# Graph layer on one core: 50 edge tiles read raw x rows gathered during the table stage, and ScalarE stores the table

## The chip, the cores and the metric

One core of one Trainium2 chip runs the kernel. The metric is the device time of the program in microseconds. The engines are TensorE (PE; its weight loads PEld), VectorE (DVE), ScalarE (ACT), GpSimd (POOL) and SyncE (SP). A queue name such as SPq is that engine's instruction stream issuing DMAs.

## The reference

One layer of message passing with a residual, on 6250 nodes of 256 values and 206250 edges of 128 values:

```python
h = np.maximum(layernorm(x), 0.0)              # rows of 256, eps 1e-5
node_t = h @ W_node + b_node                   # 6250 x 256
edge_t = edge_attr @ W_edge + b_edge           # 206250 x 256
messages = node_t[src] * edge_t
aggregated = segment_sum(messages, dst, 6250)  # dst is sorted
out = x + aggregated @ W_out + b_out
```

All is float32. `src` is random in 0..6249; `dst` is sorted, so edges that end at one node stand next to each other.

## The kernel before

Nodes come in 49 tiles of 128 rows, taken as 24 pairs and one single (`v` = 0..24), and x is loaded in 13 chunks of 4 tiles (`c`). Edges come in 1616 tiles of 128, the last of them padding. Four tiles are a quad (403 with edges), four quads a turn (`i`, 101 turns), four turns a block (`b`, 25 blocks and a last turn of 3 quads).

**Table stage.** All of x lies in SBUF (`x_sb`). For each chunk VectorE takes mean and variance (`moments`, L386, and `scales`, L400, which writes `nmr`), ScalarE normalises and clips (`normalise`, L311), TensorE transposes (`turn_h`, L611), ScalarE copies the transposed tiles out of PSUM (`copy_hT`, L322), TensorE multiplies by W_node (`node_product`, L621), and VectorE adds the bias into one of four `msg` buffers (`copy_nodes`, L410). SyncE waits for each `node_copied` and issues the store of that pair to the DRAM tensor `node_table` (L207). The x loads from chunk 4 on, the index columns `dst_i` and `src_all` (808 KB each), biases, weights and the first edge features are issued in the same SyncE stream, between those waits.

GpSimd sets constants, clears the whole aggregate `aggT` (L262), then waits for `dst_i` and `base_all`, casts both to float (L266, L268) and subtracts them into `rel` (L270). It then waits for all table stores. VectorE computes four checks on `rel` (L445 to L460) at the end of this stage. They set a flag for the case in which an edge falls outside its window; with this input that path isn't taken.

**Main stage.** Per tile GpSimd issues one indirect DMA (L283) that gathers 128 rows of 1 KB from `node_table`, by indices that VectorE copied into `src_stage` (L491), into one of 16 tile buffers (`gathered`: two halves s, each 8 tiles). Ahead of every fourth gather it waits (`msg_ready`) for the product that read these buffers 16 tiles before. Per pair of tiles: ScalarE seeds a PSUM bank with the edge bias (L349), TensorE adds the edge product (`edge_product`, L646), VectorE multiplies it by the gathered rows (`multiply`, L471, op on L479), TensorE sums the messages by destination with a one-hot matrix (`sum_pair`, L657), and per quad VectorE makes the one-hot (L466) and adds the sums into `aggT` at a position read from `base_all` (`flush`, L482). Edge features come in by SyncE, 512 KB per 8 tiles (L229).

From block 2 on each block also finishes one pair of output tiles: ScalarE copies a piece of `aggT` (L363), TensorE multiplies by W_out (L703), VectorE adds x and bias (`add_x`, L509), and ScalarE issues the store (L367). The order on each engine is written out by hand; all waits are semaphores. GpSimd's loop turns once per turn (16 gathers). VectorE's, TensorE's and ScalarE's block loops hold two or three copies of the turn, the inner ones as loops of their own.

Behind the last turn the last output pair and the last single tile are finished (L380, L603 to L607, L728) and stored by SyncE.

## Time and profile before

| | |
|---|---|
| program, median of 3 runs | 2112.82 us (2111.24 to 2117.42) |
| the profiled execution | 2117.98 us, of it span 2116.2 us |
| PE busy | 1712.4 us (81%) |
| PEld busy | 1491.2 us (70%) |
| DVE busy | 911.2 us (43%) |
| ACT busy | 531.1 us (25%) |
| POOL busy | 1545.3 us (73%) |
| gathers, `L283` | 1612, mean 947 ns |
| mean granted TensorE clock | 0.94 of full speed (2.4 GHz) |
| DMA | 340 MB, 161 GB/s over the span |

The span runs from the first instruction to the last; the program's own time is a little longer. Busy shares are averages over both stages. A busy share says how long an engine worked and not whether something waited for it, so the table doesn't name the bound: for that one reads what ended each engine's idle time, and how evenly its instructions follow each other.

The page's table of transfers gives the sizes: each x load is 512 KB, each table store 256 KB, each edge load 512 KB, each output store 256 KB.

### The profile page before, as it was taken

How to read it: one execution, taken by the hardware profiler on the slowest of the kernel's cores; microseconds unless marked ns; L12 is line 12 of the kernel's file. 1: busy time of each engine (PE TensorE's matmuls, PEld its weight loads, DVE VectorE, ACT ScalarE, POOL GpSimd, SP SyncE). 2: the span in 40 equal slices, each digit the busy share in tenths (PEclk: the TensorE clock that was granted, in tenths of full speed). 3: DMA queues.
4: the chain of work that ended last, by engine and by line, in shares of the span. 5: the costliest groups of instructions: out<-in, count | busy, mean ns of one | idle time of the engine just before them, and what ended most of it. 6: DMA issues, size and time to landing. Idle time of an engine off the chain costs nothing.

```text
span 2116.2 us, 36423 instructions
## 1 busy us (share of the span) xinstructions
PE 1712.4 (81%) x10171; PEld 1491.2 (70%) x10171; DVE 911.2 (43%) x2030; ACT 531.1 (25%) x920; POOL 1545.3 (73%) x1625
## 2 busy tenths in 40 slices
PE   7887887887887887887887878878878878878787
PEld 6666776676776776776776767767767767767676
DVE  6543444444444444444444444444444444434443
ACT  5322222222222222222222222222222222222221
POOL 3377777777777777777777777777777777777774
PEclk9999899999999999999999999999999998999998
DMA  6555555555555555555555555555555555555553
GB/s 224 170 156 156 153 164 160 166 157 160 160 163 160 159 161 162 159 155 158 170 155 166 162 155 159 169 155 159 159 164 159 160 165 159 159 159 165 159 155 113
DMA packets 123610, 340.05 MB, mean 161 GB/s; under 512 B 30196, under 2 KB 44360, under 8 KB 123592
## 3 DMA queue, kind: packets, MB, share of 16 engines
q0 software_dynamic: 77376, 211.39, 35.3%
q1 hardware_dynamic: 39960, 122.42, 16.5%
q10 hardware_dynamic: 6256, 6.03, 0.8%
q8 instruction: 7, 0.11, 0.0%
q14 instruction: 11, 0.09, 0.0%
HBM read 326.92 MB, written 12.80 MB: 161 GB/s over the span
## 4 chain that ended last, share of the span: by engine, by line
POOL 44%; issue 28%; DMA 16%; PE 5%; DVE 4%; DVEq 2%; POOLq 1%; ACT 0%; ACTq 0%
POOL gathered L283 44%; DMA gathered<-node_table,src_stage 16%; DVE msg L479 3%; PE ps_E L627 2%; PE ps_A L667 1%; DVEq L484 1%; PE ps_E L653 1%; PE ps_E L617 1%; DMA x_sb<-in_x 1%; POOLq L288 0%; DVE src_stage L491 0%; PE ps_B L685 0%; DVEq L478 0%; DVE aggT L487 0%; DMA node_table<-msg 0%
## 5 line engine op out<-in xcount | busy, mean ns | idle before, releaser
L283 POOL DMA_INDIRECT gathered<-node_table,src_stage x1612 | 1527.3, 947 | 526.3 <-issue 446.9
L667 PEld LDWEIGHTS ps_A<-sel,msg 128*128 128x128 f32 x6448 | 881.7, 203 | 534.2 <-issue 436.8
L667 PE MATMUL ps_A<-sel,msg 128*128 128x80 f32 x6448 | 900.0, 286 | 383.4 <-DVE msg L479 382.3
L479 DVE TENSOR_TENSOR msg<-ps_E,gathered 128x512 f32<-128x512 f32 x806 | 553.8, 687 | 967.8 <-DMA gathered<-node_table,src_stage 901.7
L653 PE MATMUL ps_E<-we_sb,e_sb 128*128 128x256 f32 x3224 | 913.7, 408 | 0.6 <-issue 0.6
L349 ACT COPY ps_E<-bias 128x512 f32<-128x512 f32 x802 | 472.9, 590 | 1528.2 <-DVE msg L479 1528.2
L653 PEld LDWEIGHTS ps_E<-we_sb,e_sb 128*128 128x128 f32 x3224 | 584.8, 202 | 51.5 <-issue 1.3
L466 DVE TENSOR_TENSOR sel<-ps_I,rel 128x320 f32<-128x320 f32 x403 | 193.9, 481 | 34.8 <-ACT aT_sb L363 33.9
L487 DVE TENSOR_TENSOR aggT<-aggT,ps_A 128x160 f32 x403 | 129.6, 322 | 161.6 <-issue 105.8
L685 PE MATMUL ps_B<-wo_sb,aT_sb 128*128 128x256 f32 x192 | 53.0, 425 | 2.0 <-ACT aT_sb L381 2.0
L627 PE MATMUL ps_E<-wn_sb,hT_sb 128*128 128x256 f32 x196 | 50.7, 405 | 0.0
L685 PEld LDWEIGHTS ps_B<-wo_sb,aT_sb 128*128 128x128 f32 x192 | 39.8, 219 | 7.6 <-ACT aT_sb L381 2.2
L627 PEld LDWEIGHTS ps_E<-wn_sb,hT_sb 128*128 128x128 f32 x196 | 37.5, 202 | 5.3
L491 DVE COPY src_stage<-src_all 128x8 int32 (+1 forms) x200 | 36.4, 182 | 0.0
L318 ACT ACTIVATE gathered<-x_sb,nmr,rstd 128x256 f32<-128x256 f32 x49 | 26.5, 589 | 16.4 <-DVE nmr L406 16.3
L617 PE MATMUL ps_E<-ident,gathered 128*128 128x128 f32 x98 | 16.6, 297 | 12.2 <-ACT gathered L318 12.0
L617 PEld LDWEIGHTS ps_E<-ident,gathered 128*128 128x128 f32 x98 | 12.2, 151 | 18.4 <-issue 9.0
L415 DVE TENSOR_TENSOR msg<-ps_E,bias 128x512 f32<-128x512 f32 (+1 forms) x25 | 16.7, 668 | 18.9 <-PE ps_E L627 18.9
L392 DVE BATCH_NORM_STATS2 stat<-x_sb 128x6 f32<-128x256 f32 x49 | 17.3, 413 | 7.6 <-DMA x_sb<-in_x 7.6
L266 POOL CAST dst_f<-dst_i 128x1616 f32<-128x1616 int32 x1 | 1.5, 1530 | 24.8 <-DMA dst_i<-in_dst 24.8
L510 DVE TENSOR_TENSOR out_sb<-ps_B,x_sb 128x512 f32<-128x512 f32 x24 | 16.4, 683 | 4.1 <-PE ps_B L685 4.1
L514 DVE TENSOR_TENSOR x_sb<-x_sb,bias 128x512 f32 (+1 forms) x23 | 15.9, 691 | 0.0
(50 smaller groups left out, 84.5 us busy)
## 6 DMA issues: line engine op xcount, KB each, us to landing
e_sb<-in_edge SPq DMA_DIRECT2D x202, 512.0 KB
gathered<-node_table,src_stage POOLq DMA_INDIRECT x1612
x_sb<-in_x SPq DMA_DIRECT2D x12, 512.0 KB, 4.2
node_table<-msg SPq DMA_DIRECT2D x24, 256.0 KB, 3.3
out<-out_sb ACTq DMA_DIRECT2D x23, 256.0 KB, 2.8
dst_i<-in_dst SPq DMA_DIRECT2D x1, 808.0 KB, 6.7
src_all<-in_src SPq DMA_DIRECT2D x1, 808.0 KB, 6.4
wn_sb<-in_w_node SPq DMA_DIRECT2D x1, 256.0 KB, 4.8
```

The costliest lines, as they stand in the source:

```text
L283: pool.indirect_dma_start(out=gathered[0:TE, s, j, :], out_offset=None, in_=node_table, in_offset=bass.IndirectOffsetOnAxis(ap=src_stage[0 ...
L318: last = nc.scalar.activation(h_sb[:, v % 2, t, :], xt(2 * v + t), ACT.Relu, bias=nmr[:, z, col:col + 1], scale=rstd[:, z, col:col + 1])
L349: nc.scalar.copy(ps_E[j % 4][0:TE], bias2[0:TE, 1, :, :]).then_inc(seeded, 1)
L466: nc.vector.tensor_tensor(sel[:, u % 2, :, :], ps_I[:, 0:WIN].unsqueeze(1).to_broadcast([P, 4, WIN]), rel[:, bass.ds(16 * i + 4 * u, 4)].u ...
L479: nc.vector.tensor_tensor(msg[0:TE, q, :, :], ps_E[q][0:TE], gathered[0:TE, s, 2 * q:2 * q + 2, :], ALU.mult).then_inc(msg_ready, 1)
L487: nc.vector.tensor_tensor(aggT[:, :, bass.ds(at, WIN)], aggT[:, :, bass.ds(at, WIN)], ps_A[u % 2][:, :, 0:WIN], ALU.add).then_inc(flushed, 1)
L491: nc.vector.tensor_copy(src_stage[:, s, :], src_all[:, bass.ds(16 * i + 16 + 8 * s, 8)]).then_inc(idx_staged, 1)
L617: last = nc.tensor.transpose(ps_T[v % 2][:, 2 * t + h, :], h_sb[:, v % 2, t, h * P:(h + 1) * P], ident[:])
L627: last = nc.tensor.matmul(ps_E[v % 2][:, t, :], hT_sb[:, v % 2, 2 * t + h, :], wn_sb[:, h, :], start=(h == 0), stop=(h == H - 1))
L653: last = nc.tensor.matmul(ps_E[j % 4][0:TE, t, :], e_sb[:, (j // 4) % 2, c * TE:(c + 1) * TE], we_sb[:], start=False, stop=True, skip_grou ...
L667: last = nc.tensor.matmul(ps_A[u % 2][:, h, 0:WIN], msg[0:TE, j % 4, t, h * P:(h + 1) * P], sel[0:TE, u % 2, 2 * r + t, :], start=(r == 0 ...
L685: last = nc.tensor.matmul(sums[:, t * D:(t + 1) * D], turned(h, t), wo_sb[:, h, :], start=(h == 0), stop=(h == H - 1))
```

## The change

1. *Raw rows.* In each of the 25 blocks, tiles 62 and 63 are no longer gathered from `node_table`. Their x rows are gathered from the input x into a new buffer `raw` (50 tiles, 50 KB per partition) by 50 indirect DMAs which GpSimd issues during the table stage. Their indices come in a new small input `src_raw`. During its block, each pair goes through the same steps as a table pair: statistics, scales (VectorE), root, normalise (ScalarE), transpose, copy, product with W_node (TensorE, ScalarE), bias (VectorE, `raw_rows`), and the block's last `multiply` reads it from `raw`.
2. *Space.* x is no longer kept: a ring of 4 chunks (`x_ring`) is loaded by SyncE, each load waiting for `h_ready` of the chunk four before. Each block loads its two x tiles again (`x_res`), the last three come as `x_last`.
3. *Stores.* The table stores are issued by ScalarE (`store_nodes`), in its step v that of pair v - 2, behind `copy_hT(v)` and `normalise(v + 2)`. Table and x are laid out so that a partition holds consecutive rows: a store writes runs of 2 KB instead of 1 KB.
4. *Preparation.* GpSimd clears 2048 of 13312 columns of `aggT`; VectorE clears 3072, and ScalarE copies zeros over the other 8192 behind the table stage. The casts of `dst` and `base` go to ScalarE, the subtraction `rel` to VectorE; the first 256 columns ahead of the main stage, the others in turn 2, with the checks (`find_far`). The flags are set after turn 4, the bias of the last tiles is added after turn 6.
5. *Loops.* GpSimd's loop turns once per block (62 gathers); the other engines' block loops are written with all four turns in the body. Indices for a turn are copied four turns ahead, 16 columns at once.

```diff
             load_x(0)
             load_x(1)
...
-            for v in range(NPAIR):
-                sp.wait_ge(node_copied, v + 1)
-                sp.dma_start(rows_of(node_table, 2 * v, 2), msg[:, v % 4, :, :]).then_inc(node_stored[v % 4], 16)
-                if v % 2 == 0 and v // 2 + 4 < NQ:
-                    load_x(v // 2 + 4)
-                if v == 7:
-                    sp.dma_start(dst_i[:], dst).then_inc(dst_loaded, 16)
+            for c in range(4, NQ):
+                load_x(c)
+                if c == 6:
+                    sp.dma_start(dst_i[:, 0:NCUT], dst[:, 0:NCUT]).then_inc(dst_loaded, 16)
+                    sp.dma_start(src_all[:, 0:NCUT], src[:, 0:NCUT]).then_inc(idx_loaded, 16)
...
-            pool.memset(aggT[:], 0.0).then_inc(agg_zero, 1)
-
-            pool.wait_ge(consts_set, 3)
-            pool.wait_ge(dst_loaded, 16)
-            pool.tensor_copy(dst_f[:], dst_i[:]).then_inc(idx_cast, 1)
...
+            pool.memset(agg_flat[:, 0:ZP], 0.0).then_inc(agg_zero, 1)
+            pool.wait_ge(raw_idx_loaded, 16)
+            for r in range(RAW):
+                pool.indirect_dma_start(out=raw[:, r, :], out_offset=None, in_=x,
+                                        in_offset=bass.IndirectOffsetOnAxis(ap=src_early[:, r:r + 1], axis=0)
+                                        ).then_inc(raw_landed, 16)
             for z in range(4):
                 pool.wait_ge(node_stored[z], 16 * stores_in(z))
...
+            def gather_block(b):
+                for c in range(4):
+                    pool.wait_ge(idx_staged, 4 * b + c + 1)
+                    gather(b, c, 0)
+                    gather(b, c, 1, 6 if c == 3 else 8)
+            gather_block(0)
+            with pool.Fori(1, NBLK) as b:
+                gather_block(b)
...
+            def store_nodes(v):
+                n = tiles_in(v)
+                act.wait_ge(node_copied, v + 1)
+                act.dma_start(table_cols[:, 2 * v:2 * v + n, :], msg[:, v % 4, 0:n, :]).then_inc(node_stored[v % 4], 16)
...
                 if v + 2 <= NPAIR:
                     normalise(v + 2)
+                if v >= 2:
+                    store_nodes(v - 2)
+            store_nodes(NPAIR - 1)
+            store_nodes(NPAIR)
...
+            act.wait_ge(agg_zero, 2)
+            for z in range(4):
+                nc.scalar.copy(agg_flat[:, ZD + z * ZA:ZD + (z + 1) * ZA], agg_flat[:, 0:ZA]).then_inc(agg_zero, 1)
+            act.wait_ge(dst_loaded, 32)
+            nc.scalar.copy(dst_f[:, NCUT:], dst_i[:, NCUT:]).then_inc(idx_cast, 1)
...
+                            at = (c, 2 * u + r)
+                            if at == (0, 0):
+                                raw_statistics(b)
+                            if at == (0, 4):
+                                raw_scales(b)
+                            if at == (0, 7) and done:
+                                dve.wait_ge(aT_ready, b - 1)
+                            if at == (2, 1):
+                                raw_rows(b)
+                            if at == (2, 3) and done:
+                                bias_x(b)
+                            if at == (3, 2) and done:
+                                finish_block(b)
+                    if turns == 4:
+                        stage_indices(b, c)
+                    if isinstance(b, int) and (b, c) == (0, 2):
+                        find_far()
...
+            def edge_block(b):
+                for c in range(4):
+                    for j in range(8):
+                        edge_product(4 * b + c, j + 2)
+                        sum_pair(4 * b + c, j)
+                        if (c, j) == (1, 2):
+                            raw_turn(b)
+                        if (c, j) == (1, 6):
+                            raw_product(b)
+                        if (c, j) == (2, 5) and not (isinstance(b, int) and b < 2):
+                            block_product(b)
```

## Rows read from the trace of the kernel before

**Rows 1.** Waits, whole run: engine, line, releaser: us in total, times, longest.
```profile
POOL gathered L283 <- issue: 446.9, 1467, 0.3
POOL gathered L283 <- DMA node_table<-msg: 35.5, 1, 35.5
POOL dst_f L266 <- DMA dst_i<-in_dst: 24.8, 1, 24.8
POOL gathered L283 <- DVE src_stage L491: 23.2, 76, 0.3
```

**Rows 2.** Timeline of GpSimd: start us, us, instruction; first, third and last gather.
```profile
79.17 1.52 POOL L283 DMA_INDIRECT gathered<-node_table,src_stage  x1 [35.53 <-DMA node_table<-msg]
82.26 1.29 POOL L283 DMA_INDIRECT gathered<-node_table,src_stage  x1 [0.30 <-issue]
...
2096.36 0.95 POOL L283 DMA_INDIRECT gathered<-node_table,src_stage  x1 [0.30 <-issue]
```

**Rows 3.** Timeline of one half turn: its first gather and its two products.
```profile
1040.13 0.94 POOL L283 DMA_INDIRECT gathered<-node_table,src_stage  x1 [0.30 <-issue]
...
1048.18 0.69 DVE L479 TENSOR_TENSOR msg<-ps_E,gathered 128x512 f32<-128x512 f32 x1 [1.30 <-DMA gathered<-node_table,src_stage]
...
1049.65 0.68 DVE L479 TENSOR_TENSOR msg<-ps_E,gathered 128x512 f32<-128x512 f32 x1
```

**Rows 4.** Timeline of TensorE: edge products of two pairs in succession.
```profile
1050.78 1.07 PE L653 MATMUL ps_E<-we_sb,e_sb 128*128 128x256 f32 x4
...
1052.54 1.07 PE L653 MATMUL ps_E<-we_sb,e_sb 128*128 128x256 f32 x4
```

**Rows 5.** Windows: stretch, length, busy us, granted clock, DMA share, GB/s.
```profile
20.00:30.00 10.00, 9.95 (x53) 8.14 (x52) 6.46 (x25) 7.31 (x17) 0.00 (x0) 1.00 0.68 211
1010.00:1012.50 2.50, 2.50 (x21) 2.37 (x19) 0.69 (x2) 0.59 (x1) 1.89 (x2) 1.00 0.35 105
1600.00:2000.00 400.00, 327.22 (x1959) 286.41 (x1959) 170.43 (x370) 96.68 (x166) 302.58 (x320) 0.94 0.53 161
```

**Rows 6.** Timeline of the table stage: GpSimd's subtraction, VectorE and ScalarE.
```profile
40.59 3.06 POOL L270 TENSOR_TENSOR rel<-dst_f,base_f 128x1616 f32<-128x1616 f32 x1
40.71 2.95 DVE L406 SCALAR_TENSOR_TENSOR nmr<-mv,rstd 128x4 f32<-128x4 f32 x1
...
54.69 1.09 ACT L318 ACTIVATE gathered<-x_sb,nmr,rstd 128x256 f32<-128x256 f32 x2 [1.05 <-DVE nmr L406]
...
59.15 0.16 DVE L406 SCALAR_TENSOR_TENSOR nmr<-mv,rstd 128x4 f32<-128x4 f32 x1
59.34 1.09 ACT L318 ACTIVATE gathered<-x_sb,nmr,rstd 128x256 f32<-128x256 f32 x2 [1.05 <-DVE nmr L406]
...
66.10 0.43 DVE L392 BATCH_NORM_STATS2 stat<-x_sb 128x6 f32<-128x256 f32 x1 [2.13 <-DMA x_sb<-in_x]
```

**Rows 7.** By tile: ScalarE's output stores (ns); the table stores' landing times.
```profile
L367 ACTq DMA_DIRECT2D out<-out_sb x23: 382/382/457, 325.3 to 2086.5; - x23
...
DMA to landing us min/median/max: 2.1/3.3/7.9
```

**Rows 8.** Groups by line and form: count | busy us, mean ns | idle before.
```profile
L349 ACT COPY ps_E<-bias 128x512 f32<-128x512 f32 x802 | 472.9, 590 | 1528.2 <-DVE msg L479 1528.2
L627 PE MATMUL ps_E<-wn_sb,hT_sb 128*128 128x256 f32 x196 | 50.7, 405 | 0.0
L617 PE MATMUL ps_E<-ident,gathered 128*128 128x128 f32 x98 | 16.6, 297 | 12.2 <-ACT gathered L318 12.0
L262 POOL MEMSET aggT<- 128x13312 f32 x1 | 11.2, 11182 | 0.0
L447 DVE TENSOR_TENSOR dst_i<-dst_i,rel 128x1616 f32<-128x1616 f32 x1 | 1.8, 1841 | 0.0
```

**Rows 9.** The page's part 3, the instruction queues: packets, MB, share.
```profile
q8 instruction: 7, 0.11, 0.0%
q14 instruction: 11, 0.09, 0.0%
```

More of the change, by code:

```diff
@@ L230, in load_edges, with edge_block @@
                              edge[bass.ds(g, 1), :, :].rearrange("a k e -> k a e")).then_inc(e_loaded[s], 16)
-            with sp.Fori(1, IT) as i:
-                load_edges(i, 0)
-                load_edges(i, 1)
+            def edge_block(b, first=0):
+                for c in range(first, 4):
+                    load_edges(4 * b + c, 0)
+                    load_edges(4 * b + c, 1)
+                    if c == 0 and not (isinstance(b, int) and b < 2):
+                        sp.wait_ge(out_ready, b - 1)
+                        sp.dma_start(x_res, rows_of(x, 2 * b - 4, 2)).then_inc(x_res_loaded, 16)
+            edge_block(0, 1)
+            edge_block(1)
+            with sp.Fori(2, NBLK) as b:
+                edge_block(b)
+            load_edges(IT - 1, 0)
+            load_edges(IT - 1, 1)
             sp.wait_ge(flag_ready, 1)
@@ L349, in seed, with raw_roots, raw_normalise, raw_copy_hT @@
                 nc.scalar.copy(ps_E[j % 4][0:TE], bias2[0:TE, 1, :, :]).then_inc(seeded, 1)
-            def seeds(lo, hi):
-                with act.Fori(lo, hi) as i:
-                    for j in range(8):
-                        seed(i, j)
-            for m in range(4):
-                act.wait_ge(bank_open, m + 1)
-                nc.scalar.copy(ps_E[m][0:TE], bias2[0:TE, 1, :, :]).then_inc(seeded, 1)
-            seeds(0, 8)
-            with act.Fori(2, NBLK) as b:
-                seeds(b * 4, b * 4 + 1)
+            def raw_roots(b):
+                act.wait_ge(raw_moments, b + 1)
+                nc.scalar.activation(raw_root[:], raw_mv[:, :, 1], ACT.Sqrt, bias=eps_col[:, 0:1]).then_inc(raw_rooted, 1)
+            def raw_normalise(b):
+                act.wait_ge(raw_scaled, b + 1)
+                if not (isinstance(b, int) and b == 0):
+                    act.wait_ge(raw_turned, b)
+                for t in range(2):
+                    last = nc.scalar.activation(raw_h[:, t, :], raw[:, bass.ds(2 * b + t, 1), :].rearrange("p a d -> p (a d)"),
+                                                ACT.Relu, bias=raw_shift[:, t:t + 1], scale=raw_scale[:, t:t + 1])
+                last.then_inc(raw_h_ready, 1)
+            def raw_copy_hT(b):
+                act.wait_ge(raw_turned, b + 1)
+                nc.scalar.copy(hT_sb[:, 0, :, :], ps_B[:].rearrange("p (a n) -> p a n", a=4)).then_inc(raw_hT_ready, 1)
+            def copy_aT(b):
                 act.wait_ge(flushed, 16 * b + 4)
@@ L687, in out_product, with raw_turn @@
                 return last
-            pe.wait_ge(weights_loaded, 32)
+            def raw_turn(b):
+                pe.wait_ge(raw_h_ready, b + 1)
+                if not (isinstance(b, int) and b < 2):
+                    pe.wait_ge(out_ready, b - 1)
+                for t in range(2):
+                    for h in range(H):
+                        last = nc.tensor.transpose(ps_B[:, (2 * t + h) * P:(2 * t + h + 1) * P],
+                                                   raw_h[:, t, h * P:(h + 1) * P], ident[:])
+                last.then_inc(raw_turned, 1)
@@ L757 @@
     nt = -(-n // 128)
-    x_tiles = np.zeros((nt * 128, d), x.dtype)
-    x_tiles[:n] = x
-    x_tiles = x_tiles.reshape(nt, 128, d).transpose(1, 0, 2).reshape(128, nt * d)
+    x_rows = np.zeros((nt * 128, d), x.dtype)
+    x_rows[:n] = x
+    blocks = (tiles - 16) // 64
+    src_cols = by_tile(src, 64 * (blocks + 1), 0)
+    src_raw = src_cols.reshape(128, blocks + 1, 64)[:, :blocks, 62:64].reshape(128, 2 * blocks)
     edge = np.zeros((tiles * TE, k), edge_attr.dtype)
```

373 lines of the change are left out of this document (241 added, 132 removed).

## The prediction

> **What bounds the kernel now.** I read the waits first. GpSimd issues the 1612 gathers, and in the main stage each is preceded by the same 0.3 us, whoever is named as releaser: 1467 times "issue", 76 times VectorE's index copy, never longer than 0.3 us. The real waits are two: 24.8 us for `dst_i` and 35.5 us for the last store of the node table [rows 1], both ahead of the first gather. So after the table GpSimd never stands still. The timeline gives the pace: first gather at 79.17 us, last at 2096.36 us, 1611 steps in 2017.2 us, 1.252 us each [rows 2]. The span is 79.2 us of table building, 2017 us of gathers, and 19.8 us from the last gather to the end of the span (2116.2 us). The program's time was 2118.0 us, 1.8 us more.
>
> How loose is everything else? A half turn is four tiles, about 5.0 us of GpSimd. Its first gather is issued at 1040.13, its two products start at 1048.18 and 1049.65 and the second ends at 1050.33 [rows 3]. The same buffers are asked for 16 gathers (20.0 us) after 1040.13, so VectorE is 9.8 us early. TensorE, when not kept waiting, starts the next pair of tiles 1.76 us after the last (1050.78 and 1052.54) [rows 4]; 32 pairs of a block are 56.3 us of the 80 us that GpSimd takes for 64 gathers. Its granted clock over 400 us was 0.94 of 2.4 GHz [rows 5]. GpSimd alone is the bound.
>
> **The change part by part.**
> 1. *50 gathers leave the main stage.* Two of each block's 64 tiles are read from `raw`, in all 25 blocks. 50 x 1.252 = 62.6 us less between the first and the last table gather [rows 2]. GpSimd's loop now turns once per 62 gathers; the turn cost nothing visible before, so nothing is gained.
>
> 2. *The 50 raw gathers* are issued while GpSimd was idle (both waits of [rows 1]). They start when the shortened memset is done: 2048 of 13312 columns of 11.18 us, 1.7 us, so at about 4.5 us [rows 8]. 50 x 1.25 = 62.6 us takes them to about 67 us, and the last lands some 4 us later, ahead of 79 us. Cover: 8 us; beyond that each microsecond counts fully. Two gathers that ran beside VectorE's big passes took 1.52 and 1.29 us instead of 0.95 [rows 2]; if all 50 took 0.57 us more, they would end at 96 us, the upper bound of this term.
>
> 3. *The table stage* (first table gather at 79.2 us). (a) GpSimd's `rel` subtraction (3.06 us at 40.59) goes to VectorE, behind the stage. While it ran, VectorE's `nmr` took 2.95 us instead of the 0.16 us of 59.15: 2.8 us were lost. Of the x loads, one kept VectorE waiting 2.1 us at 66.1 [rows 6]; they no longer stand in SyncE's queue behind the waits for `node_copied`, nor behind two 808 KB index loads. At best -4.9 us, at worst 0; I take -4.9, since both causes are gone. (b) ScalarE issues the stores: 0.38 us each [rows 7], right behind `normalise` and ahead of the next `copy_hT`, for which TensorE is waiting. Two pairs take 4.65 us (54.69 to 59.34) [rows 6] and contain one such place on the closed chain nmr, normalise, transpose, product, copy. Between 0 (it is issued while the 0.59 us activation still runs) and 12 x 0.38 = 4.6 us; I take 1.5. The store goes out two steps later than today, and `copy_nodes` wants its buffer back four pairs (9.3 us) after the last copy into it, some 6.5 us after the issue; landings took 3.3 us in the median, 7.9 at most [rows 7], so this is hidden until the queues fill. (c) One small index load ahead of the first x load: 0.4 us. (d) *DMA.* Building the table used 0.68 of the 16 engines (20 to 30 us), the gathers alone 0.35 (1010 to 1012.5 us) [rows 5]. Together 1.03: the rings are just full. 3% of 62 us is 2 us; with e_sb and the weights I take 3. Below, 0, because stores become 2 KB runs instead of 1 KB and 1.4 MB of index columns move behind the stage. Above: none of the raw traffic overlaps, 50 x 1.25 x 0.35 = 22 us. Sum of (a) to (d): 0. The table gathers start at 79 us again, between 74.7 and 101.
>
> 4. *Behind the table.* Before its seeds ScalarE copies zeros (4 x 2048 columns) and casts 1360 columns. At 0.59 us per 512 columns [rows 8] that is 9.4 + 1.6 = 11 us. Their reader is the fifth pair, 18 us after the first gather, and it starts before the gathers do: hidden; without that cover up to 11 us of the 9.8 us slack would be gone, still about 1 us for GpSimd. VectorE's `find_far` (five passes of up to 1.84 us and some small ones [rows 8], about 10 us) ran beside the first gathers and now stands in turn 2, with all products queued behind it, and behind them TensorE and GpSimd's buffer waits. The slack is 9.8 us, and 2.5 us less at a block's end, where only two gathers fill a half turn. Between 0 and 5 us, once; I take 2, since the idle time of VectorE takes part of it.
>
> 5. *Per block:* TensorE gets 4 transposes and 4 products. Per pair of tiles they were 16.6/24.5 = 0.7 us and 50.7/24.5 = 2.1 us [rows 8], so 2.8 us; with the output product it has 61 us of 77.5 us. VectorE gets about 3 us, ScalarE about 2 us, SyncE one 256 KB load. All lies beside GpSimd's gathers: 0 us, while the buffers' slack stands.
>
> 6. *The tail* is unchanged, 19.8 us.
>
> A rule of the Trainium skill speaks against parts 2 and 4. The page "SBUF — State Buffer", section "SBUF: two separate sides", says that VectorE and GpSimd share a port pair as an exclusive lock, and that a VectorE instruction in a two-port mode keeps GpSimd from writing DMA descriptors. By that rule, the raw gathers, which now run beside the table's VectorE work, would lengthen. The rows agree for two gathers beside large SBUF passes; what they say of 50 beside short ones is the bound of part 2.
>
> Sum against the profiled execution: 2118.0 - 62.6 + 0 + 2.0 = 2057.4 us. That execution lies 5.2 us above the median of the three runs (2112.8), whose highest is 2117.4. On the median's scale the sum is 2052.2; I take 2055, between the two.
>
> **The rivals.**
> *The table is late.* With the rings at 1.03, or gathers lengthened by VectorE, x loads and stores land later, `copy_nodes` and `moments` wait, TensorE's clock falls in the gaps, and the table gathers start at 85 to 101 us. For: the sum of the shares. Against: it is over by 3% only, and x is loaded four chunks ahead. Time 2118.0 - 62.6 + 6 to 22 + 2 = 2063 to 2079, up to 2082 with `find_far` at its 5 us.
>
> *Longer loop bodies reload code on GpSimd (ends slower).* The loop holds 62 gathers instead of 16, VectorE's and TensorE's four turns instead of one. In the whole run the two instruction queues moved 7 and 11 packets, 0.2 MB [rows 9]: today's loops reload nothing. If GpSimd's body no longer stays loaded, each of 24 turns of the loop waits for a transfer. The nearest row is a landing, 3.3 us in the median and 7.9 at most [rows 7]: 24 x 3.3 = 79 us, hence 2118.0 - 62.6 + 79 + 2 = 2136 us. It decides from 2.6 us per turn. Against: outer loops of four turns exist today on TensorE, and of three on VectorE, without reloads. On VectorE or TensorE the same wait is inside the slack.
> The Trainium skill has this rule: the page "Runtime: NRT & Kernel Launch", section "Instruction fetch mechanics", says that a taken branch whose target lies outside a small window of code pages stops the engine until the page is fetched. By that rule, this rival happens if the body of 62 gathers is longer than the window; no row here shows a body that long.
>
> *TensorE or the chain through VectorE becomes the bound.* Work per block 61 us at full clock: it decides when the mean granted clock falls under 61/77.5 = 0.79; at 0.76 the whole gain is gone (2118), and between lies 2080 to 2118. For: raw steps add two crossings between ScalarE, VectorE and TensorE per block. Against: 0.94 in the row, and more steady work should not lower it.
>
> *The change doesn't do what it says*, the 50 gathers still standing ahead of the table's first: then 62 us come back and the time is 2118. They wait for nothing but their indices; I count this with the late table, at its end.
>
> **How the numbers follow.** Forecast (parts 1 to 6 within their inner bounds, 2046 to 2062): 0.70. Late table: 0.17. Code reload on GpSimd: 0.07, of it 0.05 slower, 0.01 same, 0.01 faster. Another bound: 0.06, of it 0.03 faster, 0.02 same, 0.01 slower. Faster by over 0.3% (about what a measurement of this kernel can tell from no change): 0.70 + 0.17 + 0.01 + 0.03 = 0.91; same 0.03; slower 0.06. Range: below, the table at its best and no `find_far` stall, 2118.0 - 62.6 - 4.5 = 2050.9, on the median's scale 2046; above, the late table's end, 2082. It leaves out 0.13 and what the forecast misses at its edges.
>
> **What would show it.** Right: table gathers x1562 at 1.25 us apart, the last 1954 us after the first; raw gathers over by 70 us; 19.8 us behind the last gather; VectorE's `nmr` at 0.16 us throughout. The table term: the start of the first table gather against 79.2, and whether `copy_nodes` waits for `node_stored`. `find_far`: one gap of GpSimd over 0.3 us near 130 us. Wrong: gaps at each 77.5 us on GpSimd with more instruction packets (code), gaps with VectorE's product as releaser (chain), raw gathers longer than 1 us or ending behind 79 us.

## The result and the profile after

The changed kernel takes 2056.24 us in the median of four runs (2055.11 to 2059.4), the kernel before 2113.33 beside it (2111.24 to 2117.42). The ratio is 0.973, with a 95% interval of 0.9711 to 0.9749. The profiled execution of after took 2055.11 us with a span of 2053.3 us, both at a mean granted clock of 0.94. The forecast of 2055 held, but not each of its terms did.

The page of after, its instruction queues (packets, MB, share) and the groups of gathers, against the table of before and [rows 9]:

```profile
q14 instruction: 120, 0.98, 0.1%
q8 instruction: 13, 0.21, 0.0%
...
L326 POOL DMA_INDIRECT gathered<-node_table,src_stage x1562 | 1485.4, 951 | 483.8 <-issue 413.9
...
L313 POOL DMA_INDIRECT raw<-in_x,src_early x50 | 47.4, 949 | 15.1 <-issue 15.1
```

The gathers keep their mean (951 against 947 ns). One line is new in kind: 120 packets on an instruction queue that carried 11.

The waits of after, as in [rows 1]: engine, line, releaser, us in total, times, longest.

```profile
DVE msg L614 <- DMA gathered<-node_table,src_stage: 583.0, 273, 6.9
POOL gathered L326 <- issue: 413.9, 1359, 0.3
DVE sel L591 <- issue: 127.1, 21, 6.6
POOL gathered L326 <- DVE msg L614: 61.5, 202, 0.3
POOL gathered L326 <- DMA node_table<-msg: 8.3, 1, 8.3
DVE msg L517 <- DMA node_table<-msg: 3.1, 4, 1.1
```

GpSimd waits once, 8.3 us for the last table store (35.5 us before); every other gather follows its predecessor by 0.3 us. VectorE, in contrast, stands still 21 times for some 6 us with no releaser.

The timeline of GpSimd, as in [rows 2]: start us, us, instruction.

```profile
4.48 1.10 POOL L313 DMA_INDIRECT raw<-in_x,src_early  x1 [0.17 <-issue]
...
65.89 0.95 POOL L313 DMA_INDIRECT raw<-in_x,src_early  x1 [0.30 <-issue]
75.14 0.94 POOL L326 DMA_INDIRECT gathered<-node_table,src_stage  x1 [8.31 <-DMA node_table<-msg]
...
2035.03 0.94 POOL L326 DMA_INDIRECT gathered<-node_table,src_stage  x1 [0.30 <-issue]
```

With [rows 2] this splits the 62.9 us between the two spans:

| stretch | before | after | difference |
|---|---|---|---|
| start to first table gather | 79.17 | 75.14 | -4.0 |
| first to last table gather | 2017.19 | 1959.89 | -57.3 |
| last gather to the end | 19.8 | 18.3 | -1.6 |

The middle row is the 62.6 us of 50 gathers, less 5.3 us that came back. They came back here (timeline of both engines in turn 2, `find_far` on VectorE beside GpSimd's gathers):

```profile
140.05 1.57 DVE L540 TENSOR_TENSOR rel<-dst_f,base_f 128x1360 f32<-128x1360 f32 x1
140.13 2.64 POOL L326 DMA_INDIRECT gathered<-node_table,src_stage  x1 [0.30 <-DVE msg L614]
141.65 1.00 DVE L552 TENSOR_SCALAR dst_i<-rel 128x1616 f32<-128x1616 f32 x1
142.69 1.84 DVE L554 TENSOR_TENSOR dst_i<-dst_i,rel 128x1616 f32<-128x1616 f32 x1
143.08 2.27 POOL L326 DMA_INDIRECT gathered<-node_table,src_stage  x1 [0.30 <-issue]
144.57 1.84 DVE L556 SCALAR_TENSOR_TENSOR dst_i<-dst_f,dst_i 128x1616 f32<-128x1616 f32 x1
145.66 1.57 POOL L326 DMA_INDIRECT gathered<-node_table,src_stage  x1 [0.30 <-issue]
146.44 1.84 DVE L559 TENSOR_REDUCE farmax<-dst_i 128x1 f32<-128x1616 f32 x1
147.53 0.95 POOL L326 DMA_INDIRECT gathered<-node_table,src_stage  x1 [0.30 <-issue]
...
1142.36 0.68 DVE L654 TENSOR_TENSOR x_ring<-x_ring,bias 128x512 f32<-128x512 f32 x1
1142.50 1.36 POOL L326 DMA_INDIRECT gathered<-node_table,src_stage  x1 [0.30 <-DVE msg L614]
```

No gather waits longer than 0.3 us, but three of them last 2.64, 2.27 and 1.57 us instead of 0.95: 3.6 us. Fifteen more, spread over the run, take about 1.3 us: fourteen as the last row does beside VectorE's `bias_x`, one beside the bias of the last tiles, 5.2 us together. Before, eight were long: two beside the checks [rows 2], 0.9 us, and six beside the same addition of the bias to x (L514), 2.2 us. That is 5.7 us more in all, enough for the 5.3 of the table.

The rows also say which passes lengthen a gather. All eighteen gathers began their work beside a VectorE pass that reads two SBUF operands, and seventeen of them ended 0.82 us (0.83 once) after that pass, whatever its length: 144.53 and 145.35, 146.41 and 147.23, 1143.04 and 1143.86. The gather at 147.53 began beside a pass just as long, 1.84 us, that reads one SBUF operand (L559), and took 0.95. So did the gathers beside `multiply` and the one-hot, which read one operand from PSUM and one from SBUF. The one exception is the first, which ended 1.15 us after the pass it began beside, and 0.12 us after the pass of 1.00 us that followed (L552, one SBUF operand).

The windows of after, as in [rows 5], with the landing times of the table stores (3.3 us in the median in [rows 7]):

```profile
20.00:30.00 10.00, 9.95 (x54) 8.10 (x53) 6.54 (x24) 7.32 (x16) 7.56 (x9) 1.00 0.96 317
30.00:40.00 10.00, 9.10 (x49) 7.38 (x47) 6.42 (x24) 6.46 (x14) 7.56 (x9) 1.00 0.99 356
...
1600.00:2000.00 400.00, 342.00 (x2089) 303.40 (x2087) 183.26 (x395) 108.28 (x189) 302.76 (x319) 0.94 0.53 165
...
DMA to landing us min/median/max: 3.1/5.4/7.2
```

The DMA engines are full between 10 and 70 us (0.93 to 0.99), and a store lands 2 us later, yet TensorE loses little (9.10 of 10 us in the worst of these windows). The main stage has the clock of before with more TensorE work in it (342 against 327 us of 400).

### The profile page after: what moved, and what is told of

Its sections match the earlier page's. It is cut to its first block, busy times and chain, and to the rows that moved or that the text cites. A ratio compares the mean times of both kernels' runs of the same rounds, so it can differ in the third digit from the quotient of the medians.

```text
span 2053.3 us, 35845 instructions
## 1 busy us (share of the span) xinstructions
PE 1736.3 (85%) x10471; PEld 1535.3 (75%) x10471; DVE 948.9 (46%) x2107; ACT 583.8 (28%) x1027; POOL 1536.3 (75%) x1622
## 4 chain that ended last, share of the span: by engine, by line
POOL 24%; issue 22%; DMA 20%; PE 18%; DVE 9%; DVEq 5%; POOLq 0%; ACT 0%; SPq 0%; ACTq 0%
POOL gathered L326 24%; DMA gathered<-node_table,src_stage 20%; PE ps_A L836 9%; DVE msg L614 7%; PE ps_E L822 7%; DVEq L618 3%; PE ps_E L796 2%; DVE aggT L623 1%; DMA node_table<-msg 1%; PE ps_E L786 1%; DVEq L623 0%; DVEq L613 0%; PE ps_B L863 0%; PE ps_B L845 0%; DVEq L590 0%
## 5 line engine op out<-in xcount | busy, mean ns | idle before, releaser
L326 POOL DMA_INDIRECT gathered<-node_table,src_stage x1562 | 1485.4, 951 | 483.8 <-issue 413.9
L836 PE MATMUL ps_A<-sel,msg 128*128 128x80 f32 x6448 | 885.5, 283 | 299.7 <-DVE msg L614 298.4
L822 PE MATMUL ps_E<-we_sb,e_sb 128*128 128x256 f32 x3224 | 900.1, 404 | 0.0
L614 DVE TENSOR_TENSOR msg<-ps_E,gathered 128x512 f32<-128x512 f32 x781 | 536.1, 686 | 633.7 <-DMA gathered<-node_table,src_stage 583.0
L591 DVE TENSOR_TENSOR sel<-ps_I,rel 128x320 f32<-128x320 f32 x403 | 194.3, 482 | 132.4 <-issue 127.1
L863 PE MATMUL ps_B<-wn_sb,hT_sb 128*128 128x256 f32 x200 | 63.7, 475 | 0.0
L313 POOL DMA_INDIRECT raw<-in_x,src_early x50 | 47.4, 949 | 15.1 <-issue 15.1
L863 PEld LDWEIGHTS ps_B<-wn_sb,hT_sb 128*128 128x128 f32 x200 | 45.7, 239 | 7.4
L627 DVE COPY src_stage<-src_all 128x16 int32 (+1 forms) x100 | 19.5, 195 | 31.3 <-ACT aT_sb L429 31.3
L367 ACT ACTIVATE gathered<-x_ring,nmr,rstd 128x256 f32<-128x256 f32 x49 | 26.5, 589 | 12.9 <-DVE nmr L508 12.9
L418 ACT ACTIVATE x_ring<-raw,raw_shift,raw_scale 128x256 f32 (+1 forms) x50 | 27.2, 591 | 0.0
```

The lines of the kernel that those rows point to most:

```text
L326: pool.indirect_dma_start(out=gathered[:, s, j, :], out_offset=None, in_=node_table, in_offset=bass.IndirectOffsetOnAxis(ap=src_stage[:, c ...
L591: nc.vector.tensor_tensor(sel[:, u % 2, :, :], ps_I[:, 0:WIN].unsqueeze(1).to_broadcast([P, 4, WIN]), rel[:, bass.ds(16 * i + 4 * u, 4)].u ...
L614: nc.vector.tensor_tensor(msg[:, q, :, :], ps_E[q][:], rows, ALU.mult).then_inc(msg_ready, 1)
L822: last = nc.tensor.matmul(ps_E[j % 4][0:TE, t, :], e_sb[:, (j // 4) % 2, c * TE:(c + 1) * TE], we_sb[:], start=False, stop=True, skip_grou ...
L836: last = nc.tensor.matmul(ps_A[u % 2][:, h, 0:WIN], msg[0:TE, j % 4, t, h * P:(h + 1) * P], sel[0:TE, u % 2, 2 * r + t, :], start=(r == 0 ...
L863: last = nc.tensor.matmul(ps_B[:, t * D:(t + 1) * D], hT_sb[:, 0, 2 * t + h, :], wn_sb[:, h, :], start=(h == 0), stop=(h == H - 1))
```

## The experiments

Twelve kernels, one of them the changed kernel itself, ran on three further chips. The kernel before had medians of 2114.37, 2118.57 and 2119.44 us there, so kernels are compared by their ratio to it, and by the marks in their profiles.

### 1. The raw gathers behind the table

```diff
             pool.wait_ge(raw_idx_loaded, 16)
+            for z in range(4):
+                pool.wait_ge(node_stored[z], 16 * stores_in(z))
             for r in range(RAW):
...
-            for z in range(4):
-                pool.wait_ge(node_stored[z], 16 * stores_in(z))
```

> The 50 raw gathers are issued behind the wait for the table stores instead of ahead of it; all else is the changed kernel. My theory (GpSimd's instruction count sets the time, and the raw gathers are fully covered by the table stage): the last table store lands at about 75 us as before, since the rings were full but nothing waited for them; 50 x 1.25 = 62.6 us are added, so 2056 + 62 = 2118 us, and the first table gather starts at 137 to 138 us. Rival (raw traffic slows the table stage by taking DMA time): without it the last store lands several microseconds earlier, 71 us or less, and the sum is 2114 us or less.

Measured: 2116.91 us, ratio 1.0012 (1.0002 to 1.0022). The whole gain is gone. The timeline, the same window and the landing times:

```profile
74.27 1.10 POOL L315 DMA_INDIRECT raw<-in_x,src_early  x1 [69.96 <-DMA node_table<-msg]
...
20.00:30.00 10.00, 9.95 (x53) 8.16 (x52) 6.66 (x25) 7.31 (x16) 0.00 (x0) 1.00 0.73 238
...
DMA to landing us min/median/max: 2.0/2.8/4.5
```

So the gain is the overlap, and the rest of the change, taken together, shortens nothing: the table is ready 4.9 us earlier than before, and the long gathers and the rest take that back. It also gives the price of the overlap: without the raw traffic the table is ready at 74.27 us in this one execution. With it, seven executions whose table stage is that of after started their first table gather at 75.14 (after), 75.84, 75.96, 76.51, 76.52, 77.64 and 79.53 us. The raw traffic costs 0.9 to 5.3 us, 2.2 in the middle one.

### 2. SyncE issues the stores again

```diff
             for c in range(4, NQ):
+                store_nodes(2 * c - 8)
                 load_x(c)
...
+                store_nodes(2 * c - 7)
...
-                if v >= 2:
-                    store_nodes(v - 2)
-            store_nodes(NPAIR - 1)
-            store_nodes(NPAIR)
```

> The changed kernel with the table stores issued by SyncE again (in its stream with the x loads, store of pair v behind node_copied of v), ScalarE issues none. Theory A (the step of 0.38 us between normalise and copy_hT hardly lengthens the chain, which was timed at 4.65 us per two pairs in both kernels): the last store lands at the same time within the scatter of 75 to 79.5 us, total 2056 within 0.2%. Theory B (ScalarE's issues cost 1.5 us or more, up to 4.6): two pairs take less than 4.65 us and the first table gather starts 1.5 to 4 us earlier.

Measured: 2058.29 us, ratio 0.9719 (0.9704 to 0.9734), the first table gather at 76.44 us. That is inside the scatter of the seven above, so the time can't tell which engine issues the stores. The timeline of ScalarE can: here, then in after.

```profile
22.48 1.09 ACT L376 ACTIVATE gathered<-x_ring,nmr,rstd 128x256 f32<-128x256 f32 x2 [1.05 <-DVE nmr L513]
23.48 0.56 ACT L385 COPY hT_sb<-ps_E 128x512 f32<-128x512 f32 x1
```

```profile
21.74 0.60 ACT L367 ACTIVATE gathered<-x_ring,nmr,rstd 128x256 f32<-128x256 f32 x1 [1.05 <-DVE nmr L508]
21.75 0.33 ACTq L381 DMA_DIRECT2D node_table<-msg  x1
22.74 0.56 ACT L376 COPY hT_sb<-ps_E 128x512 f32<-128x512 f32 x1
```

In after the issue of a store runs beside `normalise`, and `copy_hT` starts 1.00 us behind the start of `normalise` in both kernels. The next but one pair follows at 27.13 and 26.40 us, 4.65 and 4.66 us later, as in [rows 6]. The 1.5 us of step 3b were not there.

### 3. GpSimd's subtraction taken out of the kernel before

```diff
             pool.tensor_copy(base_f[:], base_all[:]).then_inc(idx_cast, 1)
-            pool.wait_ge(idx_cast, 2)
-            pool.tensor_tensor(rel[:].rearrange("p (k t) -> p k t", t=4), dst_f[:].rearrange("p (k t) -> p k t", t=4),
-                               base_f[:].unsqueeze(2).to_broadcast([P, 4 * IT, 4]), ALU.subtract).then_inc(rel_ready, 1)
...
+            dve.wait_ge(idx_cast, 2)
+            nc.vector.tensor_tensor(rel[:].rearrange("p (k t) -> p k t", t=4), dst_f[:].rearrange("p (k t) -> p k t", t=4),
+                                    base_f[:].unsqueeze(2).to_broadcast([P, 4 * IT, 4]), ALU.subtract).then_inc(rel_ready, 1)
             dve.wait_ge(rel_ready, 1)
```

> The kernel before with one edit: the subtraction into rel runs on VectorE behind the table stage instead of on GpSimd inside it. Theory A (port: VectorE's nmr took 2.95 us instead of 0.16 because GpSimd's 3.06 us subtraction held a shared port, and TensorE's clock fell behind it): nmr takes 0.16 us throughout, no stall at 40 us, the first gather starts at 74.7 to 76.4 us instead of 79.2, total 2.8 to 4.5 us less (0.998 of before). Theory B (nmr was late through the 808 KB loads, DMA or semaphores): the stall stays, the time is the same. The last 2.1 us wait for x stays in both.

Measured: 2115.82 us, ratio 0.9985 (0.9976 to 0.9994). The timeline:

```profile
40.00 0.16 DVE L403 SCALAR_TENSOR_TENSOR nmr<-mv,rstd 128x4 f32<-128x4 f32 x1
...
73.65 1.49 POOL L280 DMA_INDIRECT gathered<-node_table,src_stage  x1 [33.81 <-DMA node_table<-msg]
...
74.18 1.84 DVE L449 SCALAR_TENSOR_TENSOR dst_i<-dst_f,dst_i 128x1616 f32<-128x1616 f32 x1
75.44 1.39 POOL L280 DMA_INDIRECT gathered<-node_table,src_stage  x1 [0.30 <-issue]
```

VectorE's `nmr` is back at 0.16 us (2.95 in [rows 6]), and the first gather starts 5.5 us earlier than in [rows 2]; the ratio gives 3.2 us. The subtraction on GpSimd did hold VectorE up, as step 3a had it. The gain is larger than the 2.8 us of the one row: before, TensorE was busy 7.18 of the 10 us from 40 on at a granted clock of 0.83, and here 9.46 at 1.00. In the other direction VectorE's passes, whose place moved with the table, lengthen two gathers again.

### 4. The checks on 16 columns

```diff
-                nc.vector.tensor_scalar(far, rel[:], 0.0, float(WIN - 1), ALU.max, ALU.min).then_inc(far_ready, 1)
+                far, part = far[:, 0:16], rel[:, 0:16]
+                nc.vector.tensor_scalar(far, part, 0.0, float(WIN - 1), ALU.max, ALU.min).then_inc(far_ready, 1)
```

> The four long passes of the checks run on 16 columns instead of 1616 (the check of the other columns is left out); the subtraction of 1360 columns stays. Theory A (port): the three gathers of 2.64, 2.27 and 1.57 us are long because VectorE's long passes hold a port that GpSimd needs; without the passes two or three of them return to 0.95 us, 1.5 to 3.6 us less, 2053 to 2055 us. Theory B (chain): the late products hold GpSimd back over msg_ready; then gaps would go and the durations would stay. In the changed kernel no gap is over 0.3 us, so B expects no change of the time.

Measured: 2055.25 us, ratio 0.9718 (0.9702 to 0.9734). The gathers beside the one large pass that is left (1.57 us at 144.40):

```profile
144.53 2.26 POOL L326 DMA_INDIRECT gathered<-node_table,src_stage  x1 [0.30 <-DVE msg L615]
...
147.09 1.07 POOL L326 DMA_INDIRECT gathered<-node_table,src_stage  x1 [0.30 <-issue]
```

Without the pass of 1.00 us and the three of 1.84, two of the three long gathers are gone: 2.2 of 3.6 us. That ties the lengthening to these passes. The first gather still ends 0.82 us behind the pass that is left, and takes 2.26 us; with the pass of 1.00 us behind it, it took 2.64. The time doesn't show the gain: this execution had its first table gather at 79.53 us, and 2 us are less than the interval.

### 5. The checks ahead of the main stage

```diff
-                    sp.dma_start(dst_i[:, 0:NCUT], dst[:, 0:NCUT]).then_inc(dst_loaded, 16)
+                    sp.dma_start(dst_i[:], dst).then_inc(dst_loaded, 16)
...
-            nc.scalar.copy(dst_f[:, 0:NCUT], dst_i[:, 0:NCUT]).then_inc(idx_cast, 1)
+            nc.scalar.copy(dst_f[:], dst_i[:]).then_inc(idx_cast, 1)
...
-            relative(0, NCUT)
+            relative(0, NTILE)
...
-                    if isinstance(b, int) and (b, c) == (0, 2):
-                        find_far()
...
+            find_far()
             dve.wait_ge(iota_shown, 1)
```

> The changed kernel with dst loaded whole during the table stage, cast whole by ScalarE, and subtraction and checks run by VectorE straight behind the table's last copy, as in the kernel before. Theory A: the long gathers at 140 us return to 0.95 us (3.7 us less), one or two gathers right behind the table stretch by about 1 us, and 0.7 MB more in a stage whose DMA share is 0.96 delay its end by 0 to 2 us: net 0 to 3 us less than the changed kernel. Theory B (the checks push the products and the chain): then the first product starts late and GpSimd shows gaps over 0.3 us near 95 us.

Measured: 2059.92 us, ratio 0.9725 (0.9712 to 0.9739). The timeline at the first gathers, and the window of 30 to 40 us:

```profile
78.30 0.94 POOL L325 DMA_INDIRECT gathered<-node_table,src_stage  x1 [11.44 <-DMA node_table<-msg]
78.32 1.85 DVE L549 TENSOR_TENSOR dst_i<-dst_i,rel 128x1616 f32<-128x1616 f32 x1
79.55 1.44 POOL L325 DMA_INDIRECT gathered<-node_table,src_stage  x1 [0.30 <-issue]
...
30.00:40.00 10.00, 6.72 (x36) 5.31 (x33) 5.68 (x19) 4.11 (x9) 7.56 (x9) 1.00 1.04 397
```

The long gathers near 140 us are gone and two shorter ones stand behind the table, 1.1 us over: 2.5 us less. But nineteen gathers met a bias pass in this execution, against fifteen in after, so that from the first to the last gather only 0.7 us are left of it (1959.15 against 1959.89). And `dst_i` now comes whole (808 KB) while the DMA engines are full. TensorE falls to 6.72 of 10 us in that window; the kernels with the raw gathers in the same place and without the whole `dst_i` had 8.33 to 9.95 there. The table is ready at 78.30 us, late, but inside the scatter of experiment 1, so that the window shows the price and the total doesn't.

### 6. Two gathers fewer per block

```diff
-                    gather(b, c, 1, 6 if c == 3 else 8)
+                    gather(b, c, 1, 4 if c == 3 else 8)
```

> 60 gathers per block instead of 62 (two more tiles of each block aren't gathered, their product reads the rows that lie in the buffer; the output is not the reference's). Theory A (GpSimd is still the bound, all else has slack): 50 x 1.25 = 62.6 us less, 1994 us. Theory B (the slack is used up: TensorE has 61 us of work per block of 75 us, VectorE stands 6 us at each block's head, and the buffers come round 2.5 us earlier): gaps of GpSimd over 0.3 us with VectorE's product as releaser in each block, 1 to 2.6 us per block, 2015 to 2056 us.

Measured: 1995.52 us, ratio 0.9438 (0.9422 to 0.9453). The last table gather starts at 1975.52 us, 59.5 us earlier than in after for 50 gathers less, although the first starts 1.4 us later; none waits over 0.3 us. GpSimd is still the only bound: the stretch from the first to the last table gather is 60.9 us shorter than in after, 1.22 us for each gather. The first 50 had brought 57.3 us there, as the long gathers took 5.3 of the 62.6 back.

### 7. A shorter loop body on VectorE

Turns 1 and 2 of each block become an inner loop, so that the body holds three copies of a turn instead of four; a few steps of the block move to turn 3.

```diff
                 for c in range(turns):
+                    if not isinstance(b, int) and c == 1:
+                        with dve.Fori(1, 3) as t:
+                            plain_turn(b, t)
+                    if not isinstance(b, int) and c in (1, 2):
+                        continue
...
-                            if at == (2, 1):
+                            if at == (3, 1):
                                 raw_rows(b)
```

> VectorE's block loop gets a shorter body: turns 1 and 2 become one copy in an inner loop; raw_rows, bias and finish move to turn 3, and TensorE's output product with them. Same work. Theory A (code reload): the wait of about 6 us without a releaser ahead of each block's first one-hot (127 us in 21 blocks) comes from the body of four turns, which no longer stays loaded; with three copies, as in the kernel before, it goes, and the instruction queue's 120 packets fall to about 20. Theory B: the wait is the loop's own register work or the ScalarE copy, then it stays. Both expect the same time, 2056 us within 0.2%, since GpSimd never waits.

Measured: 2055.7 us, ratio 0.9728 (0.9712 to 0.9745). First what after does at a block's head (timeline of VectorE), then the waits and the queue of this kernel:

```profile
1092.85 0.17 DVE L627 COPY src_stage<-src_all 128x16 int32 x1
1098.89 0.49 DVE L591 TENSOR_TENSOR sel<-ps_I,rel 128x320 f32<-128x320 f32 x1 [5.88 <-issue]
```

```profile
DVE sel L591 <- issue: 1.2, 7, 0.2
...
q14 instruction: 15, 0.12, 0.0%
```

The stops of 6 us and 105 packets are gone together, with the same work and one copy of the turn less in the body: VectorE's four copies were fetched again each time the loop jumped back. The loop turns 22 times and jumps back 21 times, as many as there are stops, and 105 packets are five for each. The steps that moved to turn 3 are the only other difference. And the time is the same. While GpSimd is the bound, 127 us of stops on VectorE cost nothing.

### 8 and 9. The same two bodies with 56 gathers per block

Both leave six more gathers of a block out; the second has also the short body of experiment 7.

```diff
-                    gather(b, c, 1, 6 if c == 3 else 8)
+                    gather(b, c, 1, 0 if c == 3 else 8)
```

> 56 gathers per block instead of 62: the last 8 tiles of each block aren't gathered apart from the raw pair, their products read the rows that lie in the buffer (the output is not the reference's); VectorE's body of four turns as in the changed kernel. GpSimd needs 70 us per block, TensorE some 61 us at full clock, and VectorE stands about 6 us at each block's head while the buffers come round after 10 us less. Theory A (the reload of code is hidden for good): 2056 - 25 x 6 x 1.25 = 1869 us. Theory B (the slack of 9.8 us is used up, the reload and the chain behind it now count): GpSimd shows gaps over 0.3 us with VectorE's product as releaser in each block, 2 to 6 us per block, 1920 to 2020 us.

> The same 56 gathers per block with VectorE's short body (turns 1 and 2 as an inner loop), which loads no code again. Theory B of the run with the long body says that this one is faster by most of the 6 us per block, up to 130 us; if the reload is hidden for good (A) both take the same time within 0.3%. GpSimd alone would give 1869 us.

Measured: 1921.67 us, ratio 0.9058 (0.9032 to 0.9083) with the long body; 1887.95 us, ratio 0.8908 (0.8894 to 0.8923) with the short one. The waits of the two, long body first:

```profile
DVE sel L591 <- issue: 119.6, 21, 6.2
POOL gathered L326 <- DVE msg L614: 94.6, 175, 4.3
```

```profile
POOL gathered L326 <- DVE msg L616: 57.9, 157, 4.3
```

Now gathers wait for VectorE's product. The longest of these waits comes once in each kernel, behind `find_far` (timeline of GpSimd, long body; at 154.08 us in the short one):

```profile
153.60 0.94 POOL L326 DMA_INDIRECT gathered<-node_table,src_stage  x1 [4.26 <-DVE msg L614]
```

The long body costs 33.7 us, 1.6 us for each of the 21 jumps back: of a stop of 6 us the slack still hides more than four. At the pace of GpSimd alone, 1.25 us for each of 150 gathers less, the program would take 187.5 us less than after on the same chip (2060.5, experiment 11), 1873 us. With the short body it is 15 us above that. Some 4 of them are the one wait behind `find_far`; the rest are waits for VectorE's product that no run here took apart.

### 10. Four more raw tiles

`RAW` is 54 instead of 50: the four last tiles of the last turn are read raw as well, two pairs more go through the raw steps in blocks 0 and 1, and four gathers less stand at the end.

```diff
-    RAW = 2 * NBLK
+    RAW = 2 * NBLK + 4
...
             gather(NBLK, 0, 0)
-            gather(NBLK, 0, 1, 4)
```

> 54 raw tiles instead of 50: the last turn's tiles 8 to 11 are read from raw as well, their two pairs computed in the free turns of blocks 0 and 1. GpSimd's idle stretch between its last raw gather and its first table gather is 8.3 us. Theory A (cover is left): the raw gathers end at 72 us, still ahead of the table, and 4 x 1.25 = 5.0 us are saved: 2051 us. Theory B (the DMA rings are full, so more raw traffic delays the table by as much): the table ends later by 1 to 4 us and 1 to 4 us of the gain are lost, 2052 to 2055 us.

Measured: 2061.27 us, ratio 0.9731 (0.9718 to 0.9744), no gain, where four gathers are 5.0 us (0.0024). The raw gathers ended at 72 us, still 5.9 us ahead of the first table gather, which started at 77.91. That is 2.8 us later than in the first profile of after, but 0.3 from the one below. The rest of the loss is in the pace: from the first to the last gather it took 1958.19 us, only 1.7 less than in after. Leaving the long gathers out, a gather follows the last by 1.2529 us here and by 1.2498 to 1.2502 in the kernels with 50 raw tiles and 60 or 62 gathers per block, some 4 us over the run. Why the pace is slower stays open.

### 11 and 12. After again, and both edits together

The third chip also ran the changed kernel unaltered, and the edits of experiments 5 (early checks) and 10 (54 raw tiles) in one kernel.

> The changed kernel once more, without an edit, on the chip of its neighbours. The start of the first table gather was 75.1 us in the first trace and 75.8 to 79.5 us in variants whose table stage is the same. Theory (the stage is full of DMA and its end scatters): it starts between 74 and 80 us and the time follows it; rival (the stage is steady and the variants changed it): 75.1 us within 0.3.

> 54 raw tiles and the early checks together. If each were worth what GpSimd's count says, 5.0 and about 2 us would be saved, 2049 us beside the changed kernel's 2056. If the table stage is bound by DMA, as the two alone suggest (0.9731 and 0.9725 of before against 0.973 for the changed kernel), 0.5 MB of raw rows and 0.7 MB of dst more delay its end by as much, and the time is that of the changed kernel within 0.2%.

Measured: after again 2060.53 us, ratio 0.9724 (0.9708 to 0.9741), first table gather at 77.64 us, and the same three long gathers (2.20, 2.27 and 1.57 us). Both edits: 2058.2 us, ratio 0.9714 (0.9697 to 0.973), first table gather at 80.00 us, the last at 2035.15. The window of 30 to 40 us of the latter:

```profile
30.00:40.00 10.00, 7.80 (x41) 6.05 (x40) 6.13 (x20) 5.22 (x12) 7.56 (x9) 1.00 1.04 395
```

The intervals overlap, so no version is shown to be faster than the change. The second has four gathers less and its checks ahead of the main stage, yet its table is 2.4 us later, with TensorE at 7.80 of 10 us in the window in which `dst_i` comes, and its pace is 1.2526 us, near that of experiment 10: part of what is taken from the gathers comes back in the table stage, and part in the slower pace.

## Why the prediction held, and where not

**Part 1, 50 gathers: right.** Undoing the overlap alone (experiment 1) brought everything back, and taking 50 more out gave 60.9 us between the first and the last gather (experiment 6).

**Part 2, the raw gathers: right, its bound was not needed.** They ran from 4.48 to 66.8 us, forecast 4.5 to 67, with 8.3 us of cover. All but the first took 0.95 us. They were not lengthened beside the table's VectorE work, which was the ground for the bound. None of that work reads two SBUF operands for longer than 0.16 us (`nmr`): the statistics read one, `copy_nodes` one and PSUM. The bound came from rows read too coarsely: the gather of 1.29 us in [rows 2] began beside a pass of 0.57 us on one partition, so size was not what lengthened it.

**Part 3, the table stage: forecast 0, measured -4.0 in the profile of after.** The terms of the sum came out as follows. (a) -4.9: the subtraction alone gave -5.5 in the profile and -3.2 in the ratio (experiment 3), and the table without raw traffic was 4.9 us early (experiment 1). (b) 1.5: 0, the issue lies beside `normalise` (experiment 2). (d) 3: 0.9 to 5.3 us over seven executions (experiment 1), so the sum scatters from -4.0 to +0.4. The 0.68 of [rows 5] from which (d) was added up is one window of the stage; without raw traffic the windows from 20 to 70 us had 0.56 to 0.83. `copy_nodes` waited for `node_stored` 3.1 us in four times where the text had it hidden. In experiment 10 it was 5.5 us, and without the raw traffic (experiment 1) none: the landings that went from 2.8 to 5.4 us are one way in which full DMA engines reach VectorE.

**Part 4, `find_far`: the step that failed.** The text had GpSimd wait for late products, in one gap of over 0.3 us near 130 us, at 2 us. There is no such gap. The gathers themselves lasted longer, 3.6 us, because they ran beside VectorE passes of 1.6 to 1.8 us on two SBUF operands, the first also beside the one of 1.00 us (experiment 4); less the 0.9 us that the checks cost before, that is 2.7. That it lies near 2 and between the bounds of 0 and 5 is luck: the slack of the buffers, on which they rested, hid the late products altogether. It was used up only at 56 gathers per block, and there the gap stands, 4.3 us (experiments 8 and 9). The rows for the longer gathers stood in [rows 2], 1.52 and 1.29 us, and were used only for part 2.

The Trainium skill, page "SBUF — State Buffer", section "SBUF: two separate sides", has this as an exclusive lock on one pair of ports: a VectorE instruction in a two-port mode, or one with two SBUF inputs beside a GpSimd instruction that reads SBUF, and the GpSimd instruction keep each other out for a whole instruction. A gather reads its indices from `src_stage` in SBUF, and the trace agrees in both directions (2.27 against 0.95 us here, 2.95 against 0.16 us in [rows 6]).

**Part 5, 0 per block: right but for 3 us in the whole run, with two things not seen.** The raw steps on TensorE, VectorE and ScalarE made no gather wait over 0.3 us. The first thing not seen are VectorE's stops of 6 us, one per block, and experiment 7 shows that they cost nothing here. The text set them beside GpSimd's reload in half a sentence and held the three copies of today against it; the fourth copy is what made the difference. The second is the bias that VectorE adds to x, 23 passes of 0.68 us on two SBUF operands. They stood in the kernel before as well (L514), where 6 gathers met one; after the change 15 met one or that of the last tiles, 3 us more. How many meet depends on where the pass stands and varies between executions: 12 to 20 where it stands in turn 2, nine and eight in experiments 7 and 9, where it stands in turn 3. That these passes lengthen the gathers is read from the timelines; no run took them out.

**Part 6, the tail: forecast 19.8, measured 18.3.** The last sums of TensorE took 2.59 us at a granted clock of 0.77 in that window, where they took 3.67 at 0.52 before. No run was aimed at it, and it scatters: after again (experiment 11) had 19.5 us, with 3.41 us for the same sums.

**The sum.** -62.6 + 0 + 2.0 against -62.6 - 4.0 + 5.3 - 1.6, that is 2057.4 against 2055.1 for the profiled execution. The terms were off by -4.0, +3.3 and -1.6 us, and it is their signs that brought the total so near. On the medians it is less near: the sum takes 60.6 us off, and the change took 57.1 off (2113.33 to 2056.24). The 2055 on record lay between two scales of the sum, 2057.4 and 2052.2, and its being 1 us off is luck.

**The rivals.** Late table: not in the profile of after, and in the latest of the seven executions 79.53 us, below the 85 where the rival began. The mechanism was real though, DMA shares of 0.93 to 1.04, and TensorE lost time in these windows. Code reload: it happened, but on VectorE, where the text had called it hidden, and not on GpSimd with its 62 gathers per turn, whose steps show no gap. The Trainium skill's rule, page "Runtime: NRT & Kernel Launch", section "Instruction fetch mechanics", that a taken branch to a target outside the loaded window waits for its page, agrees with experiment 7; its price here was 6.0 us for each jump back. Another bound: not at 62 gathers per block nor at 60; at 56 gathers wait for VectorE's product.

## What to carry to other kernels

Where one engine's issuing is the bound, a gather that can start before its own stage is worth up to its full issue time, and the test is whether it still is when taken out again. Then look at what runs beside that engine and not only at what it waits for: an instruction that is lengthened leaves no wait in the profile, only a single long row, and what to look for beside it is how many operands the neighbour reads from SBUF and when it ends, not only how long it is. A loop body that grows past what an engine keeps loaded shows as a stop without a releaser at its head and as packets on an instruction queue; it is free until the slack is used up, and then it is dear.

## What the runs showed of the hardware

- A gather of 128 rows on GpSimd took 0.95 us of its own and 0.30 to the next. When it began beside a VectorE instruction with two SBUF operands, it ended 0.82 us behind that instruction: it took 2.27 and 1.57 us beside two of 1.84 us, and 0.3 us more than alone beside one of 0.68. Beside a reduction of 1.84 us with one SBUF operand it took 0.95.
- The gather of 2.64 us had an instruction of 1.57 us with two SBUF operands and, right behind it, one of 1.00 us with one SBUF operand (a tensor-scalar operation) beside it, and ended 0.12 us behind the latter; without the latter it took 2.26 (experiment 4).
- VectorE's loop with four copies of the turn stopped for 6.0 us at each of its 21 jumps back (127.1 us in all), and the instruction queue q14 moved 120 packets, 0.98 MB. With three copies it was 1.2 us in all and 15 packets.
- GpSimd's body of 62 gathers ran without such stops: no gather waited over 0.3 us. The other instruction queue, q8, moved 13 packets, against 7 before.
- The DMA shares reached 1.04 with 397 GB/s in experiment 5, where TensorE fell to 6.72 of 10 us. A table store of 256 KB landed in 2.8 us in the median without the raw gathers, in 5.4 with them.
